# First attention and context projections with plain fp32 products

**Trace summary.** One profiled execution on the slowest core, in us unless ns is written; L12 is line 12 of the kernel. 1 busy time (PEld: TensorE's weight loads), 2 busy tenths in 40 slices (PEclk: granted clock), 3 DMA queues, 4 the chain that ended last, 5 costly groups with the idle time before them and its releaser, 6 DMA issues.

```text
span 430.0 us, 6897 instructions; the slowest of 8 cores (409.4 to 430.0 us)
## 1 busy us (share of the span) xinstructions
PE 387.3 (90%) x2663; PEld 309.2 (72%) x2663; DVE 262.1 (61%) x402; ACT 221.3 (51%) x435; POOL 168.7 (39%) x162
## 2 busy tenths in 40 slices
PE   0588999989998999998998999999899999899994
PEld 0577778768786877866677779778677666667963
DVE  3857777996979687986241143655367865324443
ACT  2555867676856676663402163506435767751130
POOL 1798968675776758684508020100110000000000
PEclk9959999999999999999999888888678888778998
DMA  8851000000000071003339000000009300000000
GB/s 214 240 175 33 2 20 2 18 14 18 2 21 0 2 211 53 2 1 109 88 103 279 5 0 0 2 0 2 0 6 316 120 2 2 0 4 1 2 0 12
DMA packets 5936, 22.34 MB, mean 52 GB/s; under 512 B 1040, under 2 KB 3088, under 8 KB 4752
## 3 DMA queue, kind: packets, MB, share of 16 engines
q1 hardware_dynamic: 5904, 21.91, 17.4%
HBM read 21.77 MB, written 0.13 MB: 51 GB/s over the span
## 4 chain that ended last, share of the span: by engine, by line
PE 76%; DVE 12%; ACT 6%; issue 3%; DMA 2%; SPq 1%; POOL 0%; DVEq 0%; POOLq 0%; ACTq 0%
PE x L974 26%; PE pv L974 22%; PE st L974 18%; PE mi L974 8%; DMA mask_ints<-in_mask 2%; DVE k_hi_lo L1689 2%; DVE recip_sum L1850 2%; PE st L1251 1%; DVE max_parts L1742 1%; ACT k_hi_lo L683 1%; DVE prob_sums_b L1689 1%; ACT cq_blocks L928 1%; ACT probs L751 1%; PE x L1101 1%; DVE max_parts L1930 1%
## 5 line engine op out<-in xcount | busy, mean ns | idle before, releaser
L1742 DVE TENSOR_REDUCE max_parts<-x 128x1 f32<-128x832 f32 x64 | 62.8, 1020 | 23.5 <-PE x L974 22.8
L974 PE MATMUL st<-q_hi_hi,k_hi_lo 128*128 128x256 f32 x208 | 57.6, 302 | 1.7 <-ACT sin_t L730 1.0
L600 POOL TENSOR_TENSOR rstd_work<-rstd_work 128x2 f32<-128x2 f32 (+1 forms) x5 | 3.9, 774 | 126.9 <-DVE rstd_work L1834 110.9
L974 PE MATMUL st<-q_lo_shift,k_hi_rows 128*128 128x256 f32 x208 | 53.3, 282 | 0.0
L974 PEld LDWEIGHTS st<-q_hi_hi,k_hi_lo 128*128 128x128 f32 x208 | 39.0, 188 | 17.6 <-issue 15.5
L751 ACT ACTIVATE probs<-st 128x512 f32<-128x512 f32 x60 | 35.2, 598 | 29.2 <-PE st L974 27.4
L524 POOL TENSOR_SCALAR k_hi_rows<-k_hi_lo 64x1664 fp32r<-64x1664 f32 x16 | 28.7, 1793 | 27.2 <-ACT k_hi_lo L683 27.0
L974 PEld LDWEIGHTS st<-q_lo_shift,k_hi_rows 128*128 128x128 f32 x208 | 39.3, 189 | 0.1
L974 PE MATMUL x<-k_hi_rows,q_hi 128*128 128x416 f32 x128 | 36.0, 372 | 2.6 <-DVE k_hi_lo L1689 1.8
L2089 DVE TENSOR_REDUCE max_cross<-x 128x1 f32<-128x512 f32 x48 | 30.6, 686 | 11.3 <-PE x L974 11.1
L751 ACT ACTIVATE probs_more<-st 128x512 f32<-128x512 f32 x44 | 25.9, 597 | 18.3 <-PE st L974 18.1
(11 more groups left out here) (348 smaller groups left out, 927.0 us busy)
## 6 DMA issues: line engine op xcount, KB each, us to landing
w_gate_up<-in_wgu SPq DMA_DIRECT2D x1, 3072.0 KB, 14.0
const_r_raw<-in_const_r SPq DMA_DIRECT2D x1, 2496.0 KB, 12.4
w_ff<-in_w SPq DMA_DIRECT2D x2, 1024.0 KB, 7.5
w_pair<-in_w SPq DMA_DIRECT2D x8, 192.0 KB, 2.4
w_down<-in_wdn SPq DMA_DIRECT2D x1, 1536.0 KB, 17.3
w_o<-in_wo SPq DMA_DIRECT2D x1, 1024.0 KB, 5.8
w_gate<-in_wg SPq DMA_DIRECT2D x1, 1024.0 KB, 10.2
w_qk<-in_wqk SPq DMA_DIRECT2D x1, 1024.0 KB, 8.6
```

The lines of the kernel that those rows point to most:

```text
L974: return pe.matmul(out, lhsT, rhs, start=start, stop=stop, skip_group_check=True)
L1742: dve.tensor_reduce(mxs[:, qt, h, half:half + 1], X[n % 2][:].rearrange("p (c n) -> p c n", c=2)[:, :, 0:QUART], AX.XY, ALU.max).then_inc( ...
```

**Starting point.**

- time, median of 2 runs: 438.47 us (431.01 to 445.93)
- profiled execution, its own time: 431.81 us
- its span, slowest core: 430.0 us (cores 409.4 to 430.0)
- TensorE busy (matmul): 387.3 us, 90%
- VectorE busy: 262.1 us, 61%
- ScalarE busy: 221.3 us, 51%
- GpSimd busy: 168.7 us, 39%
- chain that ended last: PE 76%, DVE 12%, ACT 6%, issue 3%, DMA 2%

**Task.**

```python
# L0: x (4, 256, 256), media (4, 1601, 128), 16 heads of 64
qn = layernorm(x, ln_q_g, ln_q_b)
q = qn @ Wq * scale
kv = media @ Wkv
k, v = jnp.split(kv, 2, axis=-1)
sim = jnp.einsum('bhid,bhjd->bhij', q, k)
sim = jnp.where(media_mask[:, None, None, :], sim, neg_inf)
attn = jax.nn.softmax(sim, axis=-1)
out = jnp.einsum('bhij,bhjd->bhid', attn, v)
# L1, L3
memory_proj = jnp.einsum('bme,de->bmd', memory, W_mem)
scores = jnp.einsum('bnd,bmd->bnm', hidden_states, memory_proj) / jnp.sqrt(jnp.float32(D))
attn = jax.nn.softmax(scores, axis=-1)
# L2, cross-attention part
ckv = encoder_outputs @ ckv_w
ck, cv = jnp.split(ckv, 2, axis=-1)
```

**Modification.** The context, its weights and the queries are no longer split; each of those products is one plain fp32 product. Keys and queries of a head are 64 partitions of one operand, the first head's on 0 to 63 with its row of ones and maxima on 64, the second head's on 64 to 127 with its row on 0. The score tile multiplies 65 partitions for the first head and 128 for the second; the maximum pass multiplies 64 for each, in turns, into separate banks. The mask is added by VectorE while it takes the maximum, and given to the exponential as a bias per key. The padded keys are left out of the last tile and of the second half (385 columns in place of 416). ScalarE copies the first head's part, VectorE the second's. The mask is loaded as bytes in place of 4-byte integers. The projections for the later layers and L1's and L3's scores go from three split products to one plain one.

```diff
-MAX_AT = {4: (0,), 5: (1,), 6: (2,), 7: (3,), 8: (4,), 9: (5,), 10: (6, 7)}
+MAX_AT = {4: (0,), 6: (1,), 8: (2,), 10: (3,)}
...
-        cth, ctl = sb("ctx_t_hi", [P, SK], F32R), sb("ctx_t_lo", [P, SK], F32R)
+        ct = sb("ctx_t", [P, SK])
         more = place("probs_more", [P, SLOTS - 4, 512], F32, [-(-top[0] // 64) * 64])
         ctxn = sb("ctx_rows", [P, KT, M])
-        wckh, wckl = sb("w_ckv_hi", [P, 2, P], F32R), sb("w_ckv_lo", [P, 2, P], F32R)
+        wck = sb("w_ckv", [P, 2, P])
...
-        side(0, "kst", [P, 2, SK], F32R)
-        side(0, "kh1", [P, 2, SK], F32R)
+        side(0, "kk", [P, 2, SK], F32)
+        mneg = place("mask_rows", [P, SK], F32, a)
+        maskb = place("mask_bytes", [P, SK], U8, [a[0]])
+        unread = [place(f"masked_scores{n}", [P, 2, QUART], F32, a) for n in range(2)]
...
+        def keys_of(kt):
+            return P if kt < KT - 1 else LAST
+        def quart(half):
+            return QUART1 if half else QUART
...
-            sp.dma_start(maskb[:], io["mask"][0].partition_broadcast(P)).then_inc(mask_in.handle, 16)
...
+            def const_rows(s):
+                k, q = par[s]["kk"], par[s]["qq"]
+                for n, (dst, value) in enumerate(((k[64:65, 0], 1.0), (k[0:64, 1], 0.0), (k[0:1, 1], 1.0), (q[0:64, 1], 0.0), (q[64:65, 0], 0.0))):
+                    pool.memset(dst, value).then_inc(side_rows[s].handle, 1)
+                    pool.wait_ge(side_rows[s].handle, side_rows[s].at(0, n + 1))
...
-                for h in range(2):
-                    act.activation(par[s]["qx"][0:64, h], MI[64 * h:64 * h + 64, 0:NT], ACT.Copy).then_inc(q_hi.handle, 1)
-            def dup_queries(i, s):
-                act.wait_ge(q_hi.handle, q_hi.at(i))
-                for r in (slice(0, 64), slice(64, 128)):
-                    m = act.activation(par[s]["qst"][r], r32(par[s]["qx"][0:64]), ACT.Copy)
-                m.then_inc(q_dup.handle, 1)
+                act.activation(par[s]["qq"][0:64, 0], MI[0:64, 0:NT], ACT.Copy, scale=valid[0:64, 0:1]).then_inc(q_first.handle, 1)
             def keys(i, s, j):
                 act.wait_ge(k_mm.handle, k_mm.at(i, j + 1))
-                for h in range(2):
-                    act.activation(
-                        par[s]["kst"][0:64, h, j * HALF:(j + 1) * HALF].rearrange("p (c n) -> p c n", c=2),
-                        X[j][64 * h:64 * h + 64, :].rearrange("p (c n) -> p c n", c=2)[:, :, 0:QUART],
-                        ACT.Copy).then_inc(k_hi.handle, 1)
+                w = quart(j)
+                act.activation(par[s]["kk"][0:64, 0, j * HALF:j * HALF + 2 * w].rearrange("p (c n) -> p c n", c=2),
+                               X[j][0:64, :].rearrange("p (c n) -> p c n", c=2)[:, :, 0:w], ACT.Copy).then_inc(k_first.handle, 1)
...
-                    act.activation(prob_at(i, kt), ST[kt % 2][:], ACT.Exp, scale=HD0 ** -0.5).then_inc(p_exp.handle, 1)
+                    r = keys_of(kt)
+                    act.activation(prob_at(i, kt)[0:r], ST[kt % 2][0:r], ACT.Exp, bias=mcol[0:r, kt:kt + 1], scale=HD0 ** -0.5)\
+                        .then_inc(p_exp.handle, 1)
...
             def prep_q(i, s, first=False):
-                pe.wait_ge(w_split.handle, w_split.at(i))
-                if i == 1:
-                    pe.wait_ge(side_rows.handle, side_rows.at(0))
+                pe.wait_ge(w_in[s].handle, w_in[s].at(i // 2))
                 if first:
                     pe.wait_ge(x0t_read.handle, x0t_read.at(0))
-                n = 0
                 for ch in range(DC):
-                    for w, x in ((whi, xnh), (whi, xnl), (wlo, xnh)):
-                        last = mm(MI[:, 0:NT], w[s][:, ch], x[:, ch], n == 0, n == 5)
-                        n += 1
+                    last = mm(MI[:, 0:NT], wp[s][:, ch], xnt[:, ch], ch == 0, ch == 1)
                 last.then_inc(q_mm.handle, 1)
             def prep_k(i, s, j, first=False):
+                pe.wait_ge(w_in[s].handle, w_in[s].at(i // 2))
                 if first:
-                    pe.wait_ge(cth_ready.handle, cth_ready.at(0, j + 1))
-                for n, (w, x) in enumerate(((whi, cth), (wlo, cth), (whi, ctl))):
-                    if first and n == 2:
-                        pe.wait_ge(ctl_ready.handle, ctl_ready.at(0, j + 1))
-                    for ch in range(2):
-                        o = j * HALF + ch * QUART
-                        last = mm(X[j][:, ch * 512:ch * 512 + QUART], w[s][:, 2], x[:, o:o + QUART], n == 0, n == 2)
+                    pe.wait_ge(ctx_in[j].handle, ctx_in[j].at(0))
+                w = quart(j)
+                for ch in range(2):
+                    o = j * HALF + ch * w
+                    last = mm(X[j][:, ch * 512:ch * 512 + w], wp[s][:, 2], ct[:, o:o + w])
                 last.then_inc(k_mm.handle, 1)
             def prep_v(c, bank):
                 for kt in range(2 * c, min(2 * c + 2, KT)):
                     o = (kt % 2) * 2 * P
-                    for n, (w, x) in enumerate(((wvhi, cth), (wvlo, cth), (wvhi, ctl))):
-                        last = mm(bank[:, o:o + 2 * P], x[:, kt * P:(kt + 1) * P], w[:], n == 0, n == 2)
+                    last = mm(bank[:, o:o + 2 * P], ct[:, kt * P:(kt + 1) * P], wduo[:])
                 last.then_inc(v_mm.handle, 1)
-            def max_part(i, s, n):
-                t = par[s]
-                half, qt, h = n // 4, n // 2 % 2, n % 2
-                if n % 4 == 0:
-                    pe.wait_ge(k_one.handle, k_one.at(i, half + 1))
-                if n == 0:
-                    pe.wait_ge(q_hi.handle, q_hi.at(i))
-                if n < 2:
-                    pe.wait_ge(k_hi.handle, k_hi.at(i, 2 * n + 2))
-                    pe.wait_ge(k_lo.handle, k_lo.at(i, n + 1))
+            def max_parts(i, s, u):
+                k, q = par[s]["kk"], par[s]["qq"]
+                half, qt = u // 2, u % 2
+                w = quart(half)
+                if u == 0:
+                    for signal in (q_first, q_second, k_first, k_second):
+                        pe.wait_ge(signal.handle, signal.at(i))
                 else:
-                    pe.wait_ge(max_read.handle, max_read.at(i, n - 1))
+                    pe.wait_ge(max_read.handle, max_read.at(i, 2 * u))
                 for ch in range(2):
-                    o = half * HALF + ch * QUART
-                    last = mm(X[n % 2][:, ch * 512:ch * 512 + QUART], t["qx"][:, h, qt * P:(qt + 1) * P],
-                              t["kh1"][:, h, o:o + QUART])
+                    o = half * HALF + ch * w
+                    for h in range(2):
+                        r = slice(64 * h, 64 * h + 64)
+                        last = mm(X[h][:, ch * 512:ch * 512 + w], q[r, h, qt * P:(qt + 1) * P], k[r, h, o:o + w])
                 last.then_inc(max_mm.handle, 1)
             def shifts(i):
                 pe.wait_ge(nmax.handle, nmax.at(i))
-                for qt in range(TT):
-                    tr = pe.transpose(MI[0:2, qt * P:(qt + 1) * P], nmx[:, qt, 0:2], ident)
+                for h in range(2):
+                    for qt in range(TT):
+                        o = h * NT + qt * P
+                        tr = pe.transpose(MI[0:1, o:o + P], nmx[:, qt, h:h + 1], ident)
                 tr.then_inc(nmax_t.handle, 1)
...
+                rows_of = slice(0, 65), slice(0, P)
                 def scores(kt):
                     pe.wait_ge(p_exp.handle, p_exp.at(i, max(0, kt - 1)))
-                    k = slice(kt * P, (kt + 1) * P)
+                    k = slice(kt * P, kt * P + keys_of(kt))
                     for h in range(2):
                         o = ST[kt % 2][:, h * NT:(h + 1) * NT]
-                        mm(o, t["kst"][:, h, k], t["qst"][:, h], True, False)
-                        m = mm(o, t["kh1"][:, h, k], t["q2"][:, h], False, True)
+                        m = mm(o[0:keys_of(kt)], t["kk"][rows_of[h], h, k], t["qq"][rows_of[h], h])
...
-                        m = mm(PV[r, 0:NT], par[p // 2 % 2]["v"][:, kt, c:c + 64], prob_at(i, kt)[:, h * NT:(h + 1) * NT], kt == 0, kt == KT - 1)
+                        n = keys_of(kt)
+                        m = mm(PV[r, 0:NT], par[p // 2 % 2]["v"][0:n, kt, c:c + 64], prob_at(i, kt)[0:n, h * NT:(h + 1) * NT], kt == 0, kt == KT - 1)
...
-                for n, (w, x) in enumerate(((wckh, cth), (wckh, ctl), (wckl, cth))):
-                    m = mm(ST[j % 2][:, 0:QUART], w[:, 0], x[:, c], n == 0, n == 2)
-                m.then_inc(ck_mm.handle, 1)
+                mm(ST[j % 2][:, 0:QUART], wck[:, 0], ct[:, c]).then_inc(ck_mm.handle, 1)
...
-                    mm(o, q1h[:, x], cth[:, c], True, False)
-                    mm(o, q1h[:, x], ctl[:, c], False, False)
-                    mm(o, q1l[:, x], cth[:, c], False, True).then_inc(s1_mm.handle, 1)
+                    mm(o, q1[:, x], ct[:, c]).then_inc(s1_mm.handle, 1)
...
             def queries(i, s):
-                t = par[s]
-                dve.wait_ge(q_hi.handle, q_hi.at(i))
```

(130 more changed lines are left out.)

159 lines of the change are left out of this document (37 added, 122 removed).

**Outcome.** The kernel now needs 11.4% more time.

The kernel after takes 496.32 us (median of 11 runs, 479.88 to 539.66), the kernel before 431.49 us (median of 10 runs, 431.01 to 457.34). The recorded ratio, 1.1138 (95% interval 1.1111 to 1.1165), sets 480 us against 431: slower. In most of these executions the TensorE clock of some cores was lower than that of the others; on another chip, where all eight cores ran alike in all seven runs, the kernel before took 413.21 us (412.94 to 413.85), against the 480 us that the kernel after takes when its cores run alike: 67 us, a ratio of 1.16.

The account below looks back on a forecast made before the run. TensorE was taken to bound the first attention; about +70 us there, -6 in the prologue and +2 in later stages took 430 us to 496. It predicted 498 us, range 472 to 540, with slower at 0.95.

Parts of the forecast that it names:

- TensorE bounds the attention: First attention: TensorE busy 44.89 of 46.00 us for two pairs of heads, VectorE 37.86, so TensorE bounds it.
- A score tile is dearer: First attention scores: one plain product per head for two split ones, 13 x 2 x (0.48 - 0.23) = +6.3 us a pair.
- The maximum pass costs 2.9 us a pair more: First attention: sixteen 416-column products (3.0 us) become 3,204 columns per head, 5.9 us if both heads run together.
- the dearer case of the forecast: Maximum products of the two heads don't overlap: +6 us a pair more, near 540 us; no separate chance given.
- Projections +1.5: Per pair in the first attention: keys 2.3 to 3.0 us, values 2.1 to 2.6, queries 0.7 to 0.95.
- waits that vanish -1.5: First attention: about 1.5 us a pair given back as waits vanish with the splits on VectorE, ScalarE and GpSimd.
- +10.7 - 1.5 = 9.2: First attention, per pair: +10.7 us of scores, maximum pass and projections, about 1.5 given back; prediction rounded to +9.
- The prologue is 6 us shorter: Before the attention: products start earlier as the mask transfer leading the chain shrinks to a quarter, -6 us.
- Later stages +2: Stages after the first attention: about +2 us in the sum.
- Base 430 us, sum 496, forecast 498: Whole kernel: 430 us before plus 66 from the terms gives 496; 498 us was predicted.
- +70 was forecast: First attention in total: +9 us a pair over six pairs, less in the last two, about +70 us.
- The other side: Rival: one plain product costs one split one, TensorE loses about 6 us a pair, near 385 us; faster given 0.03.

**Why the forecast held, and where its terms were off.**

The main cause is the price of a plain fp32 product on TensorE, the engine that bounds the attention. Two of them of 256 columns take 0.86 us in a row, 0.43 each, and in the score tiles 0.49 on average; a split one-pass product started every 0.117 us in a row, and two of them took 0.28 in the score tiles. One plain product in place of two or three split ones is thus more work, not less: TensorE's busy time goes from 363.8 to 442.1 us (cores at 0.99 of the clock) and a pair of heads from 23.36 to 32.62 us. With the scores and the maximum pass put into one-pass form, unsplit and so without their low bits, the changed kernel takes 403.94 us, with the scores alone 432.89, with the maximum pass alone 448.40, with neither 480. The Trainium skill, page "FP8 and Floating Point Precision", section "TensorE Precision Notes", says that true FP32 takes four passes through the array; the trace agrees, 0.43 to 0.117 being 3.7.

Where the 9.26 us of a pair went, from TensorE's records over two pairs of each kernel:

| us a pair | before | after | measured | forecast |
|---|---|---|---|---|
| score tiles | 7.17 | 12.84 | +5.7 | +6.3 |
| maximum pass | 3.23 | 6.18 | +2.9 | +2.9 |
| projections (keys, values, queries) | 5.37 | 6.35 | +1.0 | +1.5 |
| transposes of the maxima | 0.22 | 0.44 | +0.2 | none |
| values times probabilities, their sums | 6.83 | 6.80 | 0.0 | none |
| TensorE idle | 0.56 | 0.00 | -0.6 | -1.5 |

Point by point:

- *TensorE bounds the attention.* Right. It was busy 44.89 of 46.00 us before and is busy 46.00 of 46.00 after, although VectorE's share fell from 37.86 to 20.07 us. What the splits cost on VectorE, ScalarE and GpSimd was not on the path, so taking it away bought almost nothing.
- *A score tile is dearer with one plain product per head than with two split ones, by 6.3 us a pair.* Right, and a little too high: 5.7 measured. (The sum as written, 26 x (0.48 - 0.23), gives 6.5.) Both prices in it were too low, 0.49 for 0.48 and 0.28 for 0.23, as the first product of a group comes later behind products of another shape. One row of each kernel, before and after, has eight score records behind sixteen of the value products (start, us, what):

```profile
62.05 1.15 PE st L974 x8
```

```profile
71.18 1.93 PE st L914 x8
```

They are the same two score tiles, as eight split products and as four plain ones. With the scores alone made plain in the kernel before (low queries, mask and maxima left out of them), that kernel went from 413.21 to 445.01 us and a pair from 23.36 to 27.55: 5.0 us of work, less the 0.56 of idle time and 0.2 in the maximum pass.
- *The maximum pass costs 2.9 us a pair more, if the two heads on different 64 partitions run together.* The condition holds: with both heads' products taken from the same 64 partitions the step of four took 3.06 us in place of 1.67 and the kernel 524 in place of 480. That was the dearer case of the forecast, put near 540. Against the old pass, one-pass on 128 partitions, the new one costs 2.9 us a pair more, as forecast; plain against one-pass on 64 partitions it is 3.9.
- *Projections +1.5, waits that vanish -1.5.* Both were put too high: the projections cost 1.0 us a pair, and TensorE had only 0.56 us of waits to give back. Four transposes of the maxima in place of two, +0.2, were not in the sum. A pair gained 9.26 us where +10.7 - 1.5 = 9.2 was forecast: the terms for work were 1.1 us too high and the waits given back 0.9, and the missing transposes make up the rest. That these misses cancel is luck.
- *The prologue is 6 us shorter, as the mask transfer shrinks to a quarter.* This step failed. The first pair's maxima are complete at 35.31 us after, 35.92 before, on the slowest cores; over all eight cores the mean is 33.2 for 35.2. The start did come forward: the queries are multiplied at 15.86 us and no longer at 20.80, although the byte mask still stands at the head of the chain, with 8.04 us for 10.01 (the first product waits for one signal that counts the small mask and the broadcast one together). What is won there is lost in the four steps of the first maximum pass:

```profile
20.77 1.62 PE x L914 x8
24.55 1.69 PE x L914 x8
28.30 1.59 PE x L914 x8
31.81 1.59 PE x L914 x8
```

Each fills both wide banks, and the next starts when VectorE has read both, 3.5 to 3.8 us later. With the maximum pass alone in one-pass form the first maxima are complete at 30.38 us, 4.9 earlier, of which 0.8 come from an earlier mask.
- *Later stages +2.* About 1: from the output projection to the end, a core with a granted clock of 0.99 took 409.4 - 214.4 = 195.0 us before and 478.3 - 282.4 = 195.9 after. It is of the size of the differences between cores.
- *Base 430 us, sum 496, forecast 498.* The starting point was off, and the agreement of 498 with the median of 496.32 is partly luck. 430.0 us is the span of a core whose clock was lower behind the attention. Windows of the kernel before, on that core and then on one of the same execution that kept its clock:

```profile
core 3: us, PE busy (x) PEld busy (x) DVE busy (x) ACT busy (x) POOL busy (x), PEclk, DMA share, GB/s
60.00:154.00 94.00, 91.77 (x660) 73.42 (x660) 77.44 (x89) 65.82 (x115) 65.75 (x48) 1.00 0.04 11
...
250.00:310.00 60.00, 55.72 (x326) 47.67 (x327) 29.57 (x64) 25.55 (x71) 5.68 (x7) 0.79 0.00 1
```

```profile
core 6: us, PE busy (x) PEld busy (x) DVE busy (x) ACT busy (x) POOL busy (x), PEclk, DMA share, GB/s
60.00:154.00 94.00, 91.77 (x662) 73.31 (x658) 77.56 (x90) 65.78 (x115) 65.81 (x48) 1.00 0.05 14
...
250.00:310.00 60.00, 53.23 (x385) 44.77 (x385) 34.84 (x74) 27.34 (x75) 5.99 (x9) 1.00 0.03 10
```

Both run at 1.00 through the attention, with the same work in it; then one has 0.79 and the other 1.00, and the spans are 430.0 and 409.4 us. The kernel after kept 0.98 and more on all cores in the execution that was profiled. Between cores with a full clock the change costs about 67 us (480 against 413), which the forecast of +66 had: +67.3 from the first maxima to the output projection where +70 was forecast, -0.6 on the slowest core ahead of it where -6 was, and +1 behind. The recorded +49 (480 against 431) has a lower clock of the kernel before in it, and the medians have such cores on both sides.
- *The other side: a plain product costs what one split product does, 385 us.* Refuted by the 0.43 against 0.117 us. Nearest to it comes the changed kernel with one-pass products in scores and maximum pass, at 403.94 us.

**What to carry to other kernels.**

Count what a product costs on the engine that bounds, not how many there are: one plain fp32 product replaced two or three split one-pass ones at a loss here, and by 0.43 against 0.117 us it would need about four to break even, which is an estimate. The splits that other engines made off the path were nearly free: while they were made TensorE was idle only 0.56 us in a pair of 23.36. Contractions of 64 rows are worth placing on different halves of the partitions, since two of them then cost what one does; here they wrote separate banks, and a shared one was not tried.

**What the runs showed of the hardware.**

- Two heads on different 64 partitions overlap whatever their order in the queue: in turns (0, 1, 0, 1) the kernel takes 480 us, as 0, 0, 1, 1 it takes 480.97, and only from the same 64 does the step go from 1.67 to 3.06 us. The Trainium skill, page "TensorEngine Tiling (Array Packing)", section "Key Properties", says that different tiles can run their weight loads and matmuls in parallel; the two steps agree with it.
- Two score products took 0.87 us behind full-array products and 1.06 behind the value products (64 columns) or a maximum step (64 rows). No run shows what the 0.2 us are for.
- A broadcast of the mask over 128 partitions as bytes took 8.04 us in the chain of the slowest core, as 4-byte integers 10.01. Over all cores and runs it took 4.4 to 9.1 us as bytes and 8.7 to 10.7 as integers: a quarter of the bytes never took a quarter of the time.
- The granted clock fell on some pairs of cores after the attention, in the profiled execution of the kernel before to 0.79 from 250 to 310 us, with the same instructions as on cores that kept 1.00; on another chip it fell on none in seven executions of that kernel, but in one of four of the changed kernel with its maximum products reordered (521.12 us, four cores at 0.90 to 0.92). What decides it stays open.
